# Causal attention with a gated feed-forward branch on eight cores: how the row maxima enter the last score slot of each head pair

### What is the reference?

```
xn = layernorm(x)                                   # x: (4, 1024, 128)
k, q, v = xn W_K, xn W_Q, xn W_V                    # 16 heads of 64
scores  = tril(k q) / sqrt(64), later keys at -1e10
attn    = softmax(scores); out = W_O (attn v)
g = silu(relu(xn W1 + b1) W2 + b2)
return x + out * g
```

### What does the change do?

In slot 5 (tiles 6 and 7) the two `ones_r` by `less_max` products of each head, of 128 and of 64 columns, are gone. In their place one product of 256 columns for each head is issued ahead of the scores and opens the accumulation. Its moving operand is a view of `less_max` as two stretches of 128 columns whose starts are 64 apart: the first is the last 128 queries (tile 6), the second begins at the last 64 queries (tile 7) and runs 64 columns past them, into columns by which `less_max` has been made longer and which hold zeros. The last 64 columns written to PSUM are not read by the exponential. The score products of both tiles then accumulate onto it. Slots 0 to 4 are as before.

```
-        less_max = [sb(f"less_max{i}", [P, OWN], F32R) for i in range(3)]
+        less_max = [sb(f"less_max{i}", [P, OWN + STEP], F32R) for i in range(3)]
...
+                    if s == NS - 1:
+
+                        for h in (0, 1):
+                            row = lm[lo_half(h), OWN - 2 * STEP:OWN]
+                            both = bass.AP(row.tensor, row.offset, [list(row.ap[0]), [STEP, 2], [1, 2 * STEP]])
+                            mm(pair_of(e)[:, h, 0:4 * STEP], ones_r[lo_half(h), :], both, start=True, stop=False)
                     for j, col in SLOTS[s][0]:
                         tile, seen = slice(j * P, (j + 1) * P), slice(STEP * j, OWN)
-                        for k, q in ((kh, qh), (kl, qh), (kh, ql), (ones_r, lm)):
+                        products = [(kh, qh), (kl, qh), (kh, ql)] + [(ones_r, lm)] * (s < NS - 1)
+                        for n, (k, q) in enumerate(products):
                             for h in (0, 1):
                                 if q is lm and j == 0:
                                     pe.wait_ge(m_ready, 2 * p + h + 1)
                                 last = mm(pair_of(e)[:, h, col:col + queries_of(j)],
                                           k[lo_half(h), :] if q is lm else k[lo_half(h), tile],
-                                          q[lo_half(h), seen], start=(k is kh and q is qh), stop=(q is lm))
+                                          q[lo_half(h), seen], start=(n == 0 and s < NS - 1),
+                                          stop=(n == len(products) - 1 and (s < NS - 1 or j == TILES - 1)))
                     last.then_inc(scored, 1)
...
-                        tiles = less_max[p % 3][row:row + QT, :].rearrange("r (t q) -> r t q", t=QT)
+                        tiles = less_max[p % 3][row:row + QT, 0:OWN].rearrange("r (t q) -> r t q", t=QT)
```

### What did one profiled run look like?

How to read it: one execution, slowest core, us unless ns; L and a number is a source line. 1 busy time by engine, 2 the same in 40 slices (tenths; PEclk the granted TensorE clock), 3 DMA queues, 4 the chain that set the end, 5 groups by cost and what they waited for, 6 DMA issues and landing times.

```text
span 153.8 us, 3323 instructions; the slowest of 8 cores (151.5 to 153.8 us)
## 1 busy us (share of the span) xinstructions
PE 146.8 (95%) x1212; PEld 105.6 (69%) x1212; DVE 107.6 (70%) x287; ACT 99.4 (65%) x191; POOL 88.4 (58%) x87
## 2 busy tenths in 40 slices
PE   6959999999999999999999999999999999999990
PEld 5558788476966857983667678894778596686560
DVE  2684788449799794898997776589786524942454
ACT  3349669896694799689356876597688798040010
POOL 4239200000199699306996798089999999997020
PEclk9999999999999999999999999999999999999999
DMA  4997000000000000000010011001000021102202
GB/s 135 220 316 253 7 0 6 2 0 0 4 0 0 0 4 0 0 4 1 1 70 6 1 38 37 0 14 58 5 0 0 5 69 44 31 10 61 75 0 68
DMA packets 5372, 5.94 MB, mean 39 GB/s; under 512 B 2412, under 2 KB 3436, under 8 KB 5356
## 3 DMA queue, kind: packets, MB, share of 16 engines
q1 hardware_dynamic: 5068, 5.47, 12.3%
q10 hardware_dynamic: 288, 0.26, 0.6%
HBM read 5.41 MB, written 0.29 MB: 37 GB/s over the span
## 4 chain that ended last, share of the span: by engine, by line
PE 91%; DMA 3%; DVE 3%; issue 0%; SPq 0%; DVEq 0%
PE pair L598 26%; PE z_ps L613 20%; PE pair L580 9%; PE pair L476 4%; PE pair L485 4%; PE pair L481 4%; PE pair L635 4%; DMA tokens<-x 3%; PE pair L545 3%; PE pair L623 3%; PE pair L546 2%; PE pair L547 2%; PE pair L567 2%; PE pair L613 2%; DVE tokens L821 2%; PE z_ps L501 1%
## 5 line engine op out<-in xcount | busy, mean ns | idle before, releaser
L453 POOL TENSOR_TENSOR acc<-acc,prob 128x768 f32<-128x768 f32 (+5 forms) x44 | 52.5, 1193 | 6.1 <-DVE prob L901 1.1
L755 ACT ACTIVATE prob<-pair 128x896 f32<-128x896 f32 (+4 forms) x48 | 37.3, 812 | 15.0 <-PE pair L598 14.7
L613 PE MATMUL z_ps<-prob,vals 128*64 128x256 f32 (+7 forms) x240 | 32.5, 406 | 0.0
L613 PEld LDWEIGHTS z_ps<-prob,vals 128*64 128x64 f32 x240 | 15.2, 136 | 15.1 <-issue 10.2
L446 POOL COPY acc<-prob 128x128 f32<-128x128 f32 x8 | 2.3, 291 | 40.3 <-DVE prob L901 31.3
L883 DVE TENSOR_REDUCE part_max<-pair 128x2 f32<-128x1024 f32 x16 | 19.4, 1223 | 7.0 <-PE pair L580 6.8
L901 DVE SCALAR_TENSOR_TENSOR prob<-prob,seen_ps 128x128 f32<-128x128 f32 (+1 forms) x56 | 15.4, 298 | 10.5 <-ACT prob L755 10.5
L876 DVE CUSTOM_DVE_ANT_0 pair<-pair,consts_sb,part_max 128x256 f32<-128x256 f32 (+1 forms) x32 | 18.4, 624 | 4.4 <-PE pair L580 4.4
L674 ACT ACTIVATE less_max<-turned 4x128 fp32r<-4x128 f32 x64 | 19.6, 306 | 1.9 <-DVE turned L956 1.0
L598 PE MATMUL pair<-q_hi,k_hi 64*128 64x448 f32 (+7 forms) x128 | 20.4, 314 | 0.0
L598 PE MATMUL pair<-less_max,ones_r 64*128 64x448 f32 (+7 forms) x128 | 20.3, 311 | 0.0
(11 more groups left out here) (103 smaller groups left out, 253.7 us busy)
## 6 DMA issues: line engine op xcount, KB each, us to landing
tokens<-recip_rows SPq DMA_DIRECT2D x14, 128.0 KB, 2.9
early<-wqkv SPq DMA_DIRECT2D x3, 384.0 KB, 8.6
wo_sb<-wo SPq DMA_DIRECT2D x1, 512.0 KB, 8.3
tokens<-x ACTq DMA_DIRECT2D x2, 128.0 KB, 3.9
tokens<-x SPq DMA_DIRECT2D x2, 128.0 KB, 3.7
early<-w SPq DMA_DIRECT2D x1, 256.0 KB, 5.1
early<-wqkv SPq DMA_DIRECT2D x1, 256.0 KB, 5.7
w_sb<-w SPq DMA_DIRECT2D x1, 256.0 KB, 7.2
```

Source lines behind the costliest of these rows:

```text
L453: nc.gpsimd.tensor_tensor(a[:, :, q0:OWN], a[:, :, q0:OWN], prob[:, slot % RING, :, col:col + queries_of(j)], ALU.add)\
L613: last = mm(bank[lo_half(h), q0 % bank_queries(p):q0 % bank_queries(p) + q1 - q0], vals[(p // 2) % 2][:, j, (p % 2) * P + h * DH:(p % 2) * ...
L755: nc.scalar.activation(prob[:, slot % RING, :, 0:width], pair_of(e)[:, :, 0:width], ACT.Exp)\
```

### What were the times without the change?

| | |
|---|---|
| median of 3 executions | 156.64 us (155.06 to 156.75) |
| span of the profiled execution, slowest core (core 6) | 153.8 us; the cores 151.5 to 153.8 |
| granted TensorE clock, median of either die | 1.000 |
| PE busy | 146.8 us, 95% of the span, 1,212 instructions |
| PEld busy | 105.6 us, 69% |
| DVE busy | 107.6 us, 70% |
| ACT busy | 99.4 us, 65% |
| POOL busy | 88.4 us, 58% |
| chain of waits that ended last | PE 91%, DMA 3%, DVE 3% |

### What did the forecast say?

TensorE was taken to bound the kernel (busy 95% of the span, 91% of the chain); 0.10 us less per pair, 0.8 us for eight pairs, gave 156.64 - 0.8 = 155.8 us, range 154.6 to 156.9 us.

### Faster or slower?

Change in run time: +0.76%.

| | before | after |
|---|---|---|
| median of 20 executions each | 156.62 us | 156.67 us |
| ratio after to before | | 1.0076 (95% interval 1.0046 to 1.0105) |
| the same kernel measured again, ratio | 1.0045 (0.9969 to 1.0121) | 1.0013 (0.9942 to 1.0084) |
| profiled execution, time | | 155.55 us |
| span of the core that its page shows | 153.8 us (by core 151.5 to 153.8) | 152.9 us (by core 151.3 to 153.2) |

The ratios leave out executions with a disturbed clock, and since that line is drawn from each kernel's own fastest execution (154.38 us before, 154.95 us after), they can differ from the ratio of the medians, here 1.0003. Under 157.3 us lie 18 executions of each kernel, with medians of 156.58 us before and 156.61 us after.

A forecast was written before the change was run, and what follows sets the result against it.

The forecast's parts named there:

- So a narrow product costs about as much as one of 256 columns: TensorE, slot 5: product-to-product step hardly falls with columns; two steps of about 0.11 us removed, one of about 0.12 added.
- the rival by which it would run at the full-precision rate: Slot 5's overlapping-stretch operand runs slower, 0.26 us more per pair, 158.7 us; slower by over 1% had chance 0.08.
- Since TensorE carries nearly the whole chain, most of the 0.8 us should reach the end.: End of kernel: 0.10 us less per pair, 0.8 us for eight pairs, mostly reaching the end: 156.64 to 155.8 us.
- such a loss: TensorE's stream: some of the 0.8 us may be lost where it catches up with VectorE or ScalarE and waits; unsized.
- The three longer memsets on GpSimd come once, at the start, and I put them at nothing.: Startup, GpSimd: the three lengthened memsets run once and were given no cost.

### Why was the prediction wrong?

**The main cause.** The change makes the last of the six score slots of each pair (slot 5) 0.107 us shorter, 0.86 us for eight pairs. It takes only 0.22 to 0.31 us out of TensorE's stream, the time from the first score product to the last matmul: in three pairs the event behind slot 5 waits for ScalarE's exponential of slot 4, and three more lose a third or more of their gain, one of them all, to waits a few events later. The longer memsets take up to 0.16 us of it back in the startup. And the time is that of the slowest of 8 cores: in 44 of 58 recorded executions of the kernel before and 28 of 32 of the changed one, that was a core with a mean granted clock under 0.992, mostly of 0.989, which is what 3.4 us at half clock make of a span of 154.7 us, and otherwise lower. In every profile with such a core the stretch lies in the startup, ahead of anything that the change touches in TensorE. A core with it has a span of 154.7 us, one without 152.0 us. The spans of the cores without it had a mean of 152.08 us before and 152.02 us after, a difference about as large as its standard error and small beside that 2.7 us. The medians of 20 executions were 156.62 and 156.67 us.

**"So a narrow product costs about as much as one of 256 columns", a step of 0.11 us.** Right. Slot 5 became 0.10 to 0.11 us shorter wherever nothing waited, and the product with the overlapping stretches ran at the ordinary step, 0.12 to 0.14 us; the rival by which it would run at the full-precision rate (158.7 us) fell. The Trainium skill, in "TensorE: Matmul & The Clock Gate", section "LDWEIGHTS (loading the stationary operand)", has a weight load cost its columns at 1.2 GHz, for 128 columns an estimate of 107 ns whatever the moving operand's width. The step in the trace is near that estimate, 0.11 us at 192, 128 and 64 columns alike, but the loads' own rows show 0.19 us each, and a step holds two of them, one per head; so the trace shows that the step does not follow the columns, and not that one load sets it.

**"Since TensorE carries nearly the whole chain, most of the 0.8 us should reach the end."** This is the step that failed. The share of the chain, 91%, says how much time TensorE stood on it, not that each slot has a successor that can start. The first matmul behind slot 5 writes the PSUM pair of slot 4 in pairs 0, 2 and 5 and comes only after the exponential of slot 4. These three pairs gained nothing (0.001 us or less). They gained nothing again when a second product was dropped from the slot, and 0.107 us each when the exponential was made 0.11 us shorter. Pairs 1, 3 and 4 gave back a third or more, up to all, of theirs before the next slot 5. The prediction named such a loss in one sentence and gave it no size. The trace of the kernel before had it in view: in pairs 0 and 5 the matmul behind slot 5 begins 0.05 us after the exponential of slot 4 has ended, in pair 2 0.14 us after it.

**"The three longer memsets on GpSimd come once, at the start, and I put them at nothing."** Wrong by up to 0.16 us, on a core where VectorE is held until all three end. They run while VectorE normalises the tokens, and there VectorE's statistics instructions, behind a held scaling instruction, last until the memsets end: 1.47 us with memsets of 1.45 us, 1.63 us with memsets of 1.61 us. TensorE waits for those tokens; on one core with an idle time of 1.81 us there, its granted clock then fell to 0.50 for 3.4 us. With the memsets moved behind GpSimd's weight subtractions, none of 190 core executions had such a stretch, and the kernel with the old products took 154.19 us instead of 156.5 to 156.8 us (medians, executions over 160 us left out). With the memsets moved in both kernels the change made the mean span of a core 0.14 us shorter, with them in place 0.06 us; both differences have standard errors of 0.05 to 0.07 us, so a cost of the longer memsets to the span is not shown beyond the rows above. The Trainium skill, in "GPSIMD Engine Reference", section "Key points", says that GpSimd shares its SBUF interfaces with VectorE and contends with VectorE instructions in a 2-port mode or with two SBUF inputs. The traces agree that the scaling instruction, which reads and writes SBUF, is held, though they do not show in which mode it ran; in the moved place, where VectorE reduces from PSUM, neither engine's rows grew (memsets 1.46 us, two reductions 2.36 us with and without them).

**The size of the outcome.** 155.8 us was forecast and 156.67 us measured, inside the range of 154.6 to 156.9 us. The measured ratio says 0.8% slower with an interval clear of 1, but it did not come back: the changed kernel gave 1.0013 (0.9942 to 1.0084) the second time, and the kernel before gave 1.0045 against itself. Nor is it in the medians of the first comparison: they differ by 0.05 us, and by 0.03 us among the executions under 157.3 us, 18 of each kernel (156.58 and 156.61 us). So no cost of 0.8% is shown. Of the changed kernel's first 20 executions only 2 had all cores free of the stretch. Over all recorded executions the mean clock was under 0.992 in 15.2% of core executions before and 18.8% after, 1.2 standard errors apart. That the longer memsets make it more frequent is plausible by the mechanism and is not shown; a kernel with the longer memsets alone was not run.

### What carries over to other kernels?

Before a saving on the busiest engine is counted in full, look at each place where it occurs for what frees the buffer that the engine's next instruction writes: if that instruction begins right behind the end of the buffer's last reader, 0.05 to 0.14 us behind it here, the saving will only lengthen the wait. The length of the gap is no sure sign: of four gaps of 0.20 to 0.31 us, three hid such a wait and one did not. An instruction that is only lengthened "once, at the start" has to be checked against what the other engines do at that moment, above all GpSimd beside VectorE on SBUF. On eight cores, look for what makes a single core slow before shaving tenths from all of them: here moving three memsets by 7 us was worth 2.3 to 2.6 us, the change itself at most 0.3 us.

### What did the runs show of the hardware that was not expected?

- Where GpSimd and VectorE met on SBUF, one VectorE instruction was held over several GpSimd instructions: a 128x128 scaling instruction took 2.28 us instead of 0.33 us beside a subtraction (0.72 us) and three memsets of 128x512 (1.45 us), and 0.89 us at the same place when the memsets had been moved. Two statistics instructions behind it took 1.47 us instead of 0.48 us. On another core a scaling instruction was let through after the second of three memsets (0.87 us), and the third memset then took 0.67 us instead of 0.52 us.
- TensorE's granted clock fell to half for 3.4 us after TensorE had idled for 1.81 us at a time, while another core of the same execution whose VectorE was held just as long (2.28 us, core 6, TensorE idle for 1.66 us) kept the full clock. What decided between them is not shown. Over the six cores with a stretch, the first score product came 2.8 to 3.7 us later than in the median of the other cores of the execution. In the execution with both, the core that was held at full clock had it at 31.77 us and the one with the stretch at 32.80 us, against a median of 29.98 us: 1.8 us went with the hold and a further 1.0 us with the half clock.
- TensorE's stream of 118 us repeats within 0.15 us on 57 of the 64 profiled cores, and its median over the cores within 0.07 us between two executions of a kernel; on the other seven a wait for another engine late in the stream made it 0.2 to 0.8 us longer. So an effect of 0.1 us at one place can be read from a profile that no number of timings of the slowest core would show.
